# A graph network's kernel: edge columns among the first table's blocks, a load moved from ScalarE's queue to SP's, and a phase counted while ranks are summed

### Which function is being tuned?

```python
def _rgcn_conv(x, edge_index, edge_type, W, root, bias):
    src, dst = (edge_index[0], edge_index[1])
    x_src = x[src]
    out = x @ root + bias
    for r in range(N_REL):
        mask = (edge_type == r).astype(x.dtype)
        s = jax.ops.segment_sum(x_src * mask[:, None], dst, num_segments=N_NODES)
        c = jax.ops.segment_sum(mask, dst, num_segments=N_NODES)
        mean = s / jnp.maximum(c, 1.0)[:, None]
        out = out + mean @ W[r]
    return out
...
x = _layernorm(x + _L0_gnn_ref(edge_index, edge_type_4, x, weights, roots, biases), axis=-1)
```

### What does the change do?

- The last rows of x are loaded from SP's queue instead of ScalarE's; ScalarE does a throwaway activation as soon as `ident` is there.
- The biases get a semaphore of their own, `s_b`; TensorE's first block waits for weights and roots of layer 0 alone.
- TensorE's `pe_cols` of the first table move to blocks 0, 2 and 4, `pe_rank(0)` to 17, `pe_places(0)` to 39; the transposes of ends and carries come in at blocks 28 and 41.
- On VectorE `rank_scan(0)` moves behind the first edge scans, `records` and `rank_places(0)` behind the carries. The masks of phase 0 lie in `ring`, so GpSimd waits for `s_prod`.
- Phases 1 to 3: the counts of a phase come ahead of the places of the one before.
- The planner's two starts are 172 and 87 instead of 205 and 95.

```diff
-START_PE, START_POOL = 205.0, 95.0
+START_PE, START_POOL = 172.0, 87.0
...
+        mask0 = ring[:, 0:(scn + 1) // 2].bitcast(F16)
...
+            if N % P:
+                e.dma_start(xn[0:bw[-1], NB - 1, :], x[N // P * P:N, :]).then_inc(q["s_x1"], 16)
             e.dma_start(iota[:], c_iota).then_inc(q["s_k0"], 16)
...
             e.wait_ge(q["s_tev"], 1)
+            e.wait_ge(q["s_prod"], 1)
             y_stored(e, 0)
...
-            e.wait_ge(q["s_w0"], 48)
+            e.wait_ge(q["s_w0"], 32)
...
                 pe_block(e, 0, k)
+                if k == 0:
+                    pe_cols(e, a_idx, ("s_idx", 1))
                 if k == min(2, NB - 1):
-                    pe_cols(e, a_idx, ("s_idx", 1))
-                if k == min(6, NB - 1):
                     e.wait_ge(q["s_tev"], 1)
                     pe_cols(e, a_dstf, ("s_dst", 1))
-                if k == min(8, NB - 1):
+                if k == min(4, NB - 1):
                     e.wait_ge(q["s_tev"], 2)
                     pe_cols(e, a_rel, ("s_dst", 1))
-                if k == min(24, NB - 1):
+                if k == min(17, NB - 1):
                     pe_rank(e, 0)
-                if k == min(40, NB - 1):
+                if k == min(28, NB - 1):
+                    e.wait_ge(q["s_tev"], 3)
+                    e.wait_ge(q["s_end"], 1)
...
+                if k == min(39, NB - 1):
                     pe_places(e, 0)
+                if k == min(41, NB - 1):
+                    e.wait_ge(q["s_car"], 1)
...
-            e.dma_start(bt[:], biases.rearrange("l o -> o l")).then_inc(q["s_w0"], 16)
+            e.dma_start(bt[:], biases.rearrange("l o -> o l")).then_inc(q["s_b"], 16)
...
-            if nf < NB:
-                e.dma_start(xn[0:bw[-1], NB - 1, :], x[nf * P:N, :]).then_inc(q["s_x1"], 16)
+            e.wait_ge(q["s_c"], 16)
+            e.activation(sd[:, 0:1], ident[:, 0:1], ACT.Copy)
...
-            e.wait_ge(q["s_w0"], 48)
+            e.wait_ge(q["s_b"], 16)
...
-            rank_scan(0)
-            records()
-            rank_places(0)
...
             e.sem_inc(q["s_end"], 1)
+            rank_scan(0)
             e.wait_ge(q["s_tp"], 4)
...
             e.sem_inc(q["s_car"], 1)
+            records()
+            rank_places(0)
             e.wait_ge(q["s_tp"], 5)
...
-            for i in range(1, len(pl.phases)):
-                rank_counts(i)
-                rank_scan(i)
-                rank_places(i)
+            NPH = len(pl.phases)
+            for i in range(1, NPH + 1):
+                if i < NPH:
+                    rank_counts(i)
+                if i > 1:
+                    rank_places(i - 1)
+                if i < NPH:
+                    rank_scan(i)
```

More of the change, by code:

```diff
@@ L529, in rgcn_kernel @@
         banks_of = lambda li, w: psC[pl.second[li][w]]
-        names = ("s_e0 s_e1 s_e2 s_k0 s_k1 s_c s_x0 s_x1 s_w0 s_w1 s_fill s_idx s_dst s_tot s_prod s_end s_car s_aw s_vio "
+        names = ("s_e0 s_e1 s_e2 s_k0 s_k1 s_c s_x0 s_x1 s_b s_w0 s_w1 s_fill s_idx s_dst s_tot s_prod s_end s_car s_aw s_vio "
                  "s_tp s_tev s_fl s_small s_sm s_st s_xt s_pb s_pu "
@@ L906, in tensor_engine @@
                 pe_block(e, 0, k)
+                if k == 0:
+                    pe_cols(e, a_idx, ("s_idx", 1))
                 if k == min(2, NB - 1):
-                    pe_cols(e, a_idx, ("s_idx", 1))
-                if k == min(6, NB - 1):
                     e.wait_ge(q["s_tev"], 1)
                     pe_cols(e, a_dstf, ("s_dst", 1))
-                if k == min(8, NB - 1):
+                if k == min(4, NB - 1):
                     e.wait_ge(q["s_tev"], 2)
                     pe_cols(e, a_rel, ("s_dst", 1))
-                if k == min(24, NB - 1):
+                if k == min(17, NB - 1):
                     pe_rank(e, 0)
-                if k == min(40, NB - 1):
-                    pe_places(e, 0)
[L920 to L930, removed]
+                if k == min(28, NB - 1):
+                    e.wait_ge(q["s_tev"], 3)
+                    e.wait_ge(q["s_end"], 1)
+                    for d in range(2):
+                        for w in range(2):
+                            last = e.transpose(psC[d][0:2, w * NP:(w + 1) * NP], ends[:, d, w, :], ident[0:NP, 0:NP])
+                    last.then_inc(q["s_tp"], 1)
+                if k == min(39, NB - 1):
+                    pe_places(e, 0)
+                if k == min(41, NB - 1):
+                    e.wait_ge(q["s_car"], 1)
+                    for d in range(2):
+                        c = carry[:, d, 0:NP] if d == 0 else carry[:, d, 1:NP + 1]
+                        last = e.transpose(psC[d][0:NP, 256:258], c, ident[0:2, 0:2])
+                    last.then_inc(q["s_tp"], 1)
             e.wait_ge(q["s_aw"], 1)
@@ L1262, in rank_counts @@
                 n, nw = c1 - c0, len(ws)
-                m3 = m16[:, 0:NB * n].rearrange("p (b t) -> p b t", t=n)
+                m3 = (m16 if i else mask0)[:, 0:NB * n].rearrange("p (b t) -> p b t", t=n)
                 if i == 0:
@@ L1298, in rank_scan @@
                 link(last)
-                m = m16[:, 0:NB * n]
+                m = (m16 if i else mask0)[:, 0:NB * n]
                 link(e.tensor_tensor_scan(sc[:, 0:NB * n], sc[:, 0:NB * n], m, 0.0, ALU.add, ALU.add))
```

### Where does the old version spend its time?

How to read it: one execution, slowest core, us unless ns; L and a number is a source line. 1 busy time by engine, 2 the same in 40 slices (tenths; PEclk the granted TensorE clock), 3 DMA queues, 4 the chain that set the end, 5 groups by cost and what they waited for, 6 DMA issues and landing times.

```text
span 2099.9 us, 29766 instructions
## 1 busy us (share of the span) xinstructions
PE 1663.6 (79%) x8636; PEld 1191.4 (57%) x8636; DVE 1375.2 (65%) x4230; ACT 1141.7 (54%) x1679; POOL 1486.7 (71%) x1459
## 2 busy tenths in 40 slices
PE   6802657888889999769999889978769999997743
PEld 3402544554556666447876656655458777775532
DVE  4797866899999989424269887876234242446752
ACT  4511000244557788367858767777367676764500
POOL 1088777777777777657777777777467777777774
PEclk9955665799999999889999999999879999999855
DMA  6411222233344445387855444445488777763431
GB/s 202 158 35 34 73 62 64 82 126 103 119 141 137 166 170 187 127 277 251 263 160 170 158 144 164 166 152 171 138 272 259 238 246 242 245 213 108 139 89 49
DMA packets 169227, 330.81 MB, mean 158 GB/s; under 512 B 34704, under 2 KB 85648, under 8 KB 169060
## 3 DMA queue, kind: packets, MB, share of 16 engines
q1 hardware_dynamic: 119000, 230.27, 31.7%
q0 software_dynamic: 46400, 94.97, 16.1%
q10 hardware_dynamic: 3660, 3.60, 0.7%
HBM read 210.05 MB, written 118.65 MB: 157 GB/s over the span
## 4 chain that ended last, share of the span: by engine, by line
POOL 47%; PE 17%; issue 15%; DVE 14%; DMA 3%; DVEq 1%; ACT 1%; ACTq 1%; SPq 0%; POOLq 0%
POOL ring L794 44%; DVE V L1505 5%; PE psD L1043 4%; PE psB L1043 3%; DVE S L1452 3%; POOL rows L794 3%; PE psY L836 3%; DVE V L1504 3%; DMA ring<-ytab,idxc 2%; PE psGR L959 2%; PE psRB L959 1%; DVEq L1460 1%; PE psT L836 1%; DVE node L1474 1%; DMA hrows<-yst 1%
## 5 line engine op out<-in xcount | busy, mean ns | idle before, releaser
L794 POOL DMA_INDIRECT ring<-ytab,idxc x1402 | 1417.9, 1011 | 578.4 <-issue 420.5
L1043 PE MATMUL psD<-afull,xs 128*128 128x512 f32 (+1 forms) x1862 | 623.8, 462 | 29.0 <-ACT afull L1128 11.8
L1452 DVE TENSOR_SCALAR S<-odd_f,relc,wc 128x129 f32<-128x129 f32 x1450 | 480.6, 399 | 30.6 <-PE psGR L959 19.6
L1128 ACT ACTIVATE afull<-aring 128x1024 fp32r<-128x1024 f16 (+1 forms) x375 | 366.8, 1032 | 128.9 <-PE psD L1043 55.4
L1043 PEld LDWEIGHTS psD<-afull,xs 128*128 128x128 f32 (+1 forms) x1862 | 361.2, 198 | 95.0 <-ACT afull L1178 17.3
L1505 DVE TENSOR_SCALAR V<-odd_h,recs 128x513 f16<-128x513 f16 x686 | 325.8, 475 | 0.0
L1178 ACT ACTIVATE afull<-psT 128x512 fp32r<-128x512 f32 x355 | 205.6, 594 | 183.3 <-PE psT L1059 181.0
L959 PE MATMUL psRB<-S,ring 128*128 128x128 f32 (+1 forms) x1440 | 224.6, 305 | 96.6 <-DMA ring<-ytab,idxc 92.4
L1182 ACT ACTIVATE aring<-afull 128x1024 f16<-128x1024 f32 x275 | 286.1, 1040 | 25.5 <-ACT afull L1178 0.7
L959 PE MATMUL psGR<-S,ring 128*128 128x128 f32 x1364 | 215.3, 308 | 104.7 <-DMA ring<-ytab,idxc 93.6
L959 PEld LDWEIGHTS psRB<-S,ring 128*128 128x128 f32 (+1 forms) x1440 | 206.0, 214 | 125.3 <-issue 84.2
(11 more groups left out here) (207 smaller groups left out, 1610.9 us busy)
## 6 DMA issues: line engine op xcount, KB each, us to landing
aring<-a_dram SPq DMA_DIRECT2D x180, 512.0 KB
a_dram<-aring SPq DMA_DIRECT2D x132, 512.0 KB
ytab<-yst SPq DMA_DIRECT2D x144, 256.0 KB
ring<-ytab,idxc POOLq DMA_INDIRECT x1402
hrows<-yst SPq DMA_DIRECT2D x96, 64.0 KB
yst<-hrows SPq DMA_DIRECT2D x24, 256.0 KB, 4.8
yst<-in_x SPq DMA_DIRECT2D x23, 256.0 KB, 4.2
out<-yst SPq DMA_DIRECT2D x11, 256.0 KB, 2.7
```

Source lines behind the costliest of these rows:

```text
L794: e.indirect_dma_start(rows_at(n, i, m), None, Y[li % 2], bass.IndirectOffsetOnAxis(ap=idxc[0:m, t:t + 1], axis=0)).then_inc(landed(n), 16)
L1043: last = e.matmul(bank[:], xs[0:m, s, i, :], a, start=(i == 0 and s == 0), stop=(i == NB - 1 and s == 1))
L1128: e.activation(afull[:, n % AF, 0:m, :], aring[:, cc % AS, o:o + m, :], ACT.Copy).then_inc(q["s_cv"], 1)
L1452: last = e.tensor_scalar(run3(S[:, n % NS, i, 0:P + 1]), odd128f, relc[:, t:t + 1], wc[:, t:t + 1], ALU.is_equal, ALU.mult)
```

### How fast was the old version?

| | us |
|---|---|
| median of 3 runs | 2107.09 |
| lowest and highest | 2102.64, 2108.2 |
| the profiled execution | 2101.77 |
| its span, first to last instruction | 2099.9 |
| busy in the span: PE, DVE, ACT, POOL | 1663.6, 1375.2, 1141.7, 1486.7 |
| granted TensorE clock, mean | 0.873 |

### What was expected?

The prediction took GpSimd's gathers to bound layer 0. Its terms, 4.4 + 7.2 + 0.5 + 3.4 = 15.5 us, gave 2086.3 from the profiled execution and 2091.6 from the median; it forecast the middle, 2089 us, range 2081 to 2100.

### Did it help?

Run time went down by 0.63%.

The changed kernel took 2092.05 us (median of 5 runs, 2090.08 to 2095.33), the kernel before 2107.09 us beside it (5 runs). The ratio is 0.9937, 95% interval 0.9924 to 0.9951: about 13 us faster, by more than the measurement's 0.3%. The forecast of 2089 us was 3 us off. The profiled execution has a span of 2088.4 us, 11.5 us less than before's.

A forecast was written before the change was run, and what follows sets the result against it.

The forecast's parts named there:

- block 4: First table on TensorE: block 4 at 25.0 us instead of 29.78, bounds 22.8 to 27 us.
- the first 13 gathers: Sign at the start of layer 0: these gathers on GpSimd take about 13 us instead of 20.
- first gather earlier: Head of the kernel: GpSimd's first gather at 97.1 us instead of 101.5, 4.4 us earlier (bounds 2.4 and 6.6).
- gathers of layer 0 held up less: Start of layer 0: VectorE's edge scans end sooner and lie beside fewer gathers, 7.2 us less (bounds 5 and 8).
- ring waits: Layer 0: TensorE's earlier entry can only remove GpSimd's 2.9 us of waits for it; 0.5 us taken (-5 to 2.9).
- tail of layer 0: Behind layer 0's last sum: seven blocks of the next table instead of ten, 3.4 us less (2.5 to 3.7).
- layers 1 and 2: After layer 0: same items in both kernels, so a plain shift and no gain of their own.
- one rival: All bounds fall well: 21 us of gains and later work shifting favourably against VectorE's long instructions, 2077 us; chance 0.13.
- the upper base: The median of the runs of the kernel before, from which 15.5 us less gives 2091.6 us.
- the removed issue was more than cover: Denies a rival: the removed issue was only cover, block 4 no sooner than 29 us, 2100 us; chance 0.20.
- TensorE never fell behind the ring: Denies a rival: in layer 0 GpSimd waits for sums placed behind dense work, about 2114 us with 25 us of waits; chance 0.07.
- not all bounds fell well: Denies a rival: stores cost nothing, ring waits vanish, hold-ups and tail gain most, 21 us, 2077 us; chance 0.13.

The follow-up runs named there:

- run 1: The changed kernel with the planner's two starts put back to 205 and 95: 2094.57 us, ratio 0.9955 against the kernel before.
- run 2: The kernel before with only the planner's two starts changed, to 172 and 87: 2107.23 us, ratio 1.0008.
- run 5: The changed kernel with the edge part back behind phase 0 on VectorE and its transposes behind the table's last block on TensorE: 2102.75 us, ratio 0.998.
- run 3: The changed kernel with the load of x's last 106 rows back on ScalarE's queue, without the throwaway activation: 2099.24 us, ratio 0.9966.
- run 8: Both kernels again, unaltered, one profiled execution each: 2093.71 us for the change and 2100.92 us for the kernel before.
- the best pair of starts: The changed kernel with x's later rows loaded in two pieces and the planner's starts at 165 and 95: 2080.09 us, ratio 0.9877.

### Why was the prediction right, and where it was not?

The mechanism held: GpSimd bounds layer 0, an earlier start and an undisturbed head are kept, the shorter tail counts in full, TensorE's earlier entry reaches nobody. Block 0, block 4, the waits and the first gather came as forecast. Of the other signs, the first 13 gathers took 15.6 us instead of 13, the last gather of layer 0 came at 878 us instead of 871, and layer 1 began at 899.5 instead of 893. By its terms, from the two first profiles:

| term | forecast | measured |
|---|---|---|
| first gather earlier | 4.4 | 3.5 |
| gathers of layer 0 held up less | 7.2 | -2.1 |
| ring waits | 0.5 | 3.0 |
| tail of layer 0 | 3.4 | 4.4 |
| layers 1 and 2 | 0 | 2.7 |
| sum | 15.5 | 11.5 |

That 2089 us came within 3 us is in part luck. The gathers missed their term by 9.3 us, and larger gains of the ring, the tail and the last layers gave back 6.2. The medians fell by 15.0 us and these two spans by 11.5: both profiled executions of the kernel before, 2101.77 and 2100.92 us, lie under the median of its runs, and what its slower runs spend more is in no profile. A slip in the sum changes nothing: from the upper base, 2107.1, and the lowest gain, 5, the case ends at 2102 us, not 2100.

**The step that failed** is "TensorE had 33 us to spare at the end, so none of that shows there. What shows is the tail behind the last sum". The new order was costed for TensorE and for the tail; what it does to the gathers, by moving VectorE's work against them, was put at nothing (one rival had such a shift, as a gain). Runs 1 and 2 show it from both sides: the new starts add 7.5 us of gathers to the one kernel and, by the two profiles of the kernel before, 6 to 11 to the other. The head itself came near its 7.2 us: 6.7 over the first 100 gathers, and run 5 puts 6.0 on the edge part, whose end still meets the first four gathers (1.62 us instead of 0.94 for the first). In the first 50 it is 5.5 us, as the scan of the last phase holds a gather that is behind the 50th before and among them in the change. GpSimd, before and then in the change:

```profile
202.13 4.11 POOL L794 DMA_INDIRECT rows<-ytab,idxc  x1 [0.30 <-issue]
```

```profile
173.16 3.40 POOL L798 DMA_INDIRECT rows<-ytab,idxc  x1 [0.30 <-issue]
```

So phases 1 to 3 hold up GpSimd much as they did, which is what the prediction said of them.

The Trainium skill (SBUF — State Buffer, SBUF: two separate sides) says that VectorE and GpSimd share a pair of ports by an exclusive lock, held for a whole instruction, while the other waits; of VectorE's operations it names those in a two-port mode and those with two inputs in SBUF. The 10.61 us gather beside the 10.77 us scan agrees, and so does the growth with the number of bins beside gathers 100 to 150 over all profiles: 55 to 57 us for 10 or 11 bins, 60 for 15, 62 for 17, 65 to 67 for 18, 64 for 19. The number is not all: the same 59 bins lie beside the 550 gathers in both kernels, and gathers 250 to 400 take some 6 us more in the new order with as many bins beside them (15 or 16). What holds those was not found, and why one bin costs a gather 2 us and another nothing was not tried.

**The first gather** missed by 0.9 us between block 4 (24.80, forecast 25.0) and the table's end at 90.0 us: 65.2 us instead of 64.3. The blocks at the lower clock, from 24.8 to 29.9 us, are the row that answers; the forecast had counted them inside the bound of block 4 only. Run 3, with the same order on TensorE and a granted clock of 1.00 throughout, takes 63.2 us. The 2.05 us of block 0 before, which the forecast took for the low clock, do not show it: the profile grants 1.00 there (21.36 to 25.33 us), as it does beside the 2.04 us of the change's block 0, and what makes these blocks slow is open.

**Ring waits** vanished wholly, and by the new order: run 2, with the new starts alone, has none over 0.3 us, and run 1, where TensorE enters as early, keeps 1.9 us of them. **The tail** is 4.4 instead of 3.4 us, of which the blocks give 3.9: the seven after the last sum take 9.0 us, 881.37 to 890.39 (the ten before took 12.9). Further profiles have 26.4 us of idle time before, 22.4 and 20.7 in the change, so the 1 us between forecast and measured is within the scatter. **Layers 1 and 2** were forecast as a plain shift; the 2.7 us lie within what run 8 shows of scatter, so nothing is to be explained.

The rivals: the removed issue was more than cover (block 4 came, run 3 returns 7 us); TensorE never fell behind the ring; not all bounds fell well.

### What carries over to other kernels?

When a planner's constants change, cost the whole order that they set, not only the end that they are aimed at: here VectorE's work moved beside other gathers and took back what the tail gave, and the best pair of starts was picked for a shorter tail and won by fewer hold-ups. A DMA issue that an engine's queue is slow to take is worth moving if the engine is first on the path, but ask next what the consumer waits for: here half of what block 0 gained was met by x itself, and splitting that load gave it back.

### What did the runs show of the hardware?

An issue of 53 KB held ScalarE for 12.70 us behind a 2.6 MB load on the same queue, and took 0.25 us on SP's. Which of the two, the full queue or the load ahead, makes the wait was not separated. TensorE went to 1.2 GHz (granted clock 0.50) behind 24 one-element matmuls without having been idle (run 5), and the next block took twice its time. Of the thirteen other profiles, all with these matmuls, ten show such a dip behind them and three do not.
